# A graph layer on one core: another order of loads, normalisation on ScalarE, adds on VectorE, and other banks for block 1's second layer

**Trace summary.** The page is one execution under the profiler, slowest core; times in us unless marked ns, Lnnn a source line. Parts: engine busy times, 40 slices in busy tenths (PEclk is TensorE's granted clock), DMA queues, the critical chain, the costliest instruction groups (busy, mean ns, idle before and its releaser), DMA issues.

```text
span 2026.8 us, 46174 instructions
## 1 busy us (share of the span) xinstructions
PE 1975.7 (97%) x14584; PEld 1752.0 (86%) x14585; DVE 1620.2 (80%) x2412; ACT 1170.4 (58%) x1847; POOL 836.3 (41%) x828
## 2 busy tenths in 40 slices
PE   5899999999999999999999999999999999999979
PEld 4788888888888888888888888888888888888868
DVE  9788788788788878878888887887887888788775
ACT  4565565556556556656655655655665565565544
POOL 4444444444444444434444444443444444444310
PEclk8899999999999999999999999999999999999979
DMA  7456555445444444544544444444454444444322
GB/s 180 104 105 110 96 100 96 83 83 97 89 83 95 90 84 87 96 85 87 95 87 83 92 94 83 92 92 85 85 95 89 83 97 90 83 89 95 67 63 81
DMA packets 396737, 186.03 MB, mean 92 GB/s; under 512 B 363684, under 2 KB 375024, under 8 KB 396722
## 3 DMA queue, kind: packets, MB, share of 16 engines
q1 hardware_dynamic: 362962, 99.03, 27.1%
q0 software_dynamic: 31104, 84.98, 18.7%
q10 hardware_dynamic: 2656, 1.84, 0.4%
HBM read 177.95 MB, written 5.19 MB: 90 GB/s over the span
## 4 chain that ended last, share of the span: by engine, by line
PE 95%; DVE 2%; SPq 1%; ACT 1%; issue 1%; DMA 0%; DVEq 0%; ACTq 0%
PE psM L448 16%; PE psM L449 15%; PE psM L450 15%; PE psH L433 11%; PE psH L435 11%; PE psH L434 11%; PE psT L433 4%; PE psT L435 4%; PE psT L434 4%; PE psA L463 2%; PE psT L463 1%; DVE xh L891 1%; DMA xh<-in_x_dram 0%; DVE acc L990 0%; SPq L278 0%
## 5 line engine op out<-in xcount | busy, mean ns | idle before, releaser
L371 POOL DMA_INDIRECT hg<-h_rows,idx_now x648 | 784.3, 1210 | 285.2 <-issue 157.6
L448 PE MATMUL psM<-w2e_hi,hid_hi 128*128 128x256 f32 x2580 | 733.9, 284 | 8.0 <-DVE pre L758 8.0
L449 PE MATMUL psM<-w2e_lo,hid_hi 128*128 128x256 f32 x2580 | 725.3, 281 | 0.0
L450 PE MATMUL psM<-w2e_hi,hid_lo 128*128 128x256 f32 x2580 | 725.2, 281 | 0.0
L604 ACT ACTIVATE msg<-pre 128x512 f32<-128x512 f32 x322 | 203.8, 633 | 680.5 <-DVE pre L758 680.5
L448 PEld LDWEIGHTS psM<-w2e_hi,hid_hi 128*128 128x128 f32 x2580 | 487.9, 189 | 25.5 <-issue 21.7
L449 PEld LDWEIGHTS psM<-w2e_lo,hid_hi 128*128 128x128 f32 x2580 | 487.9, 189 | 3.4
L450 PEld LDWEIGHTS psM<-w2e_hi,hid_lo 128*128 128x128 f32 x2580 | 488.0, 189 | 0.0
L758 DVE TENSOR_TENSOR pre<-psM,hg 128x512 f32<-128x512 f32 x322 | 221.9, 690 | 251.7 <-PE psM L450 251.2
L768 DVE TENSOR_TENSOR msg<-msg 128x1024 f32<-128x1024 f32 x324 | 392.1, 1210 | 30.5 <-ACT msg L604 2.3
L433 PE MATMUL psH<-eT_hi,w1e_hi 128*128 128x512 f32 x972 | 387.5, 399 | 13.4 <-DVE eT_lo L733 12.9
(11 more groups left out here) (120 smaller groups left out, 1984.5 us busy)
## 6 DMA issues: line engine op xcount, KB each, us to landing
e_in<-in_edge_attr_dram SPq DMA_DIRECT2D x644, 128.0 KB, 3.8
hg<-h_rows,idx_now POOLq DMA_INDIRECT x648, 4.2
h_rows<-h_sb SPq DMA_DIRECT2D x5, 512.0 KB, 3.0
h_sb<-xh SPq DMA_DIRECT2D x16, 160.0 KB, 5.2
out_dram<-pre SPq DMA_DIRECT2D x9, 256.0 KB, 2.1
xh<-in_x_dram SPq DMA_DIRECT2D x4, 512.0 KB, 7.0
hg<-in_x_dram SPq DMA_DIRECT2D x4, 512.0 KB, 4.3
hg<-in_L_gnn_We_dram ACTq DMA_DIRECT2D x4, 128.0 KB, 2.7
```

Of the source, the lines that this page charges most:

```text
L371: pool.indirect_dma_start(out=hg[par][:, j, :], out_offset=None, in_=htab, in_offset=bass.IndirectOffsetOnAxis(ap=idx_now[par][:, j:j + 1] ...
L448: nc.tensor.matmul(ps, hid_hi[par][:, k, c], hi[:, k, :], start=(k == 0), stop=False)
L449: nc.tensor.matmul(ps, hid_hi[par][:, k, c], lo[:, k, :], start=False, stop=False)
L450: last = nc.tensor.matmul(ps, hid_lo[par][:, k, c], hi[:, k, :], start=False, stop=(k == KH - 1))
```

**Starting point.**

| | before |
|---|---|
| median of 3 runs | 2029.21 us (2028.44 to 2029.98) |
| the profiled execution, its own time | 2028.67 us |
| its span in the trace | 2026.8 us |
| TensorE matmuls (PE) busy | 1975.7 us, 97% |
| VectorE (DVE) busy | 1620.2 us, 80% |
| ScalarE (ACT) busy | 1170.4 us, 58% |
| GpSimd (POOL) busy | 836.3 us, 41% |
| PE's share of the chain that ended last | 95% |

**Task.**

```python
h = relu(layernorm(x))                       # x: 2500 nodes x 256
e = relu(edge_attr @ We1 + be1) @ We2 + be2  # 82500 edges x 256, hidden layer of 512
msg = relu(h[src] + e)
agg = segment_sum(msg, dst, 2500)            # dst is sorted
out = relu(((1 + eps) * h + agg) @ Wn1 + bn1) @ Wn2 + bn2
return x + out
```

**Change tried.** GpSimd clears the padding, and the first load of indices no longer waits for it. The loads come in another order: x ahead of the source indices, block 1's edges between pieces of x, We2 on ScalarE's queue, the node layer's biases near the end. VectorE makes the low part of We1. Node groups 2, 3, 0 and 1 are normalised and clipped by ScalarE, one activation for each 128 nodes, group 4 by VectorE, which also adds be2 to all five. The source indices are transposed after block 1's first layer. Block 1's second layer is written to psT[1] and psT[2], which are also the banks of the sums, so the first AGG waits for block 1's PRE. The first turn of the loop is unrolled. (1 + eps) is multiplied in at the end by VectorE.

```diff
...
-        psA = [psT[1][:, 0:PIECES * FQ].rearrange("p (c f) -> p c f", c=PIECES), bank("psA", [P, PIECES, FQ])]
-        src_banks = [psM[q][:, :, :].rearrange("p a b -> p (a b)") for q in range(2)]
-        dst_banks = [psT[k][:, :] for k in range(KF)]
+        psT.append(bank("psT_sums", [P, EB]))
+        psA = [t[:, 0:PIECES * FQ].rearrange("p (c f) -> p c f", c=PIECES) for t in psT[1:3]]
+        psM_early = [t[:, :].rearrange("p (a b) -> p a b", a=2) for t in psT[1:3]]
+        dst_banks = [psT[k][:, :] for k in range(2)]
+        src_banks = [psT[k][:, :] for k in range(1, 3)]
...
-            sp.dma_start(dst_i[:, 0, :], dst[0:P * EB].rearrange("(s e) -> s e", e=EB)).then_inc(dst_in, 16)
-            sp.dma_start(dst_i[0:last, 1, :],
-                         dst[P * EB:(BLOCKS - 1) * EB].rearrange("(s e) -> s e", e=EB)).then_inc(dst_in, 16)
-            sp.dma_start(last_row(dst_i)[:, SKIP:Q, :],
-                         dst[EDGES - LEFT:EDGES].rearrange("(o s e) -> o s e", o=1, e=SL)).then_inc(dst_in, 16)
...
+            def indices(table, of, done):
+                sp.dma_start(table[:, 0, :], of[0:P * EB].rearrange("(s e) -> s e", e=EB)).then_inc(done, 16)
+                sp.wait_ge(pads_done, 3)
+                sp.dma_start(table[0:last, 1, :],
+                             of[P * EB:(BLOCKS - 1) * EB].rearrange("(s e) -> s e", e=EB)).then_inc(done, 16)
...
+            indices(dst_i, dst, dst_in)
+            sp.dma_start(last_row(dst_i)[:, SKIP:Q, :],
+                         dst[EDGES - LEFT:EDGES].rearrange("(o s e) -> o s e", o=1, e=SL)).then_inc(dst_in, 16)
             load(0, 0)
-            sp.dma_start(src_i[:, 0, :], src[0:P * EB].rearrange("(s e) -> s e", e=EB)).then_inc(src_in, 16)
-            sp.dma_start(src_i[0:last, 1, :],
-                         src[P * EB:(BLOCKS - 1) * EB].rearrange("(s e) -> s e", e=EB)).then_inc(src_in, 16)
+            x_rows(0)
+            x_rows(1)
+            load(1, EB)
+            x_rows(2)
+            x_rows(3)
+            x_rows(4)
+            sp.dma_start(xh[0:TAILN, WIN - 1, :], x[FULLN:NODES, :]).then_inc(x_in[GROUPS - 1], 16)
+            indices(src_i, src, src_in)
...
-            for g in [2, 3, 0, 1, 4]:
-                if g < DVE_GROUPS:
-                    sp.wait_ge(h_dve, g + 1)
-                else:
-                    sp.wait_ge(h_pool, g - DVE_GROUPS + 1)
+            for n, g in enumerate((DVE_GROUP, *ACT_GROUPS)):
+                sp.wait_ge(h_dve, n + 1)
...
+            nc.gpsimd.memset(dst_i[:, 1, :], -1).then_inc(pads_done, 1)
+            nc.gpsimd.memset(src_i[:, 1, :], 0).then_inc(pads_done, 1)
+            nc.gpsimd.memset(xh[:, WIN - 1, :], 0.0).then_inc(pads_done, 1)
...
-            w_lo(0, hg[0], KF, *w1["e"])
...
-            pool.wait_ge(small_in, 80)
-            for g in range(DVE_GROUPS, GROUPS):
-                pool.wait_ge(relu_act, g - DVE_GROUPS + 1)
-                nc.gpsimd.tensor_tensor(
-                    h_sb[:, g * J:(g + 1) * J, :], xh[:, g * J:(g + 1) * J, :],
-                    b2["e"][:, :].rearrange("p (o f) -> p o f", o=1).to_broadcast([P, J, F]),
-                    ALU.add).then_inc(h_pool, 1)
+            nc.gpsimd.memset(acc[:, :, :], 0.0).then_inc(acc_zero, 1)
             pool.wait_ge(src_cols, 2)
-            pool.wait_ge(wlo_done, 2)
-            pool.wait_ge(htab_out, 16 * GROUPS)
+            pool.wait_ge(w1lo_done, 1)
+            pool.wait_ge(wlo_done, 1)
...
-                    ps = psM[j // 2][:, j % 2, :]
+                        pe.wait_ge(pre_done, 2 * (b - 1 if prev is None else prev) + 1 + j // 2)
+                    ps = to[j // 2][:, j % 2, :]
...
+            pe.wait_ge(w1lo_done, 1)
+            M1(0, 0, "e", first=True)
+            M1(1, 1, "e")
+            pe.wait_ge(dst_cols, 2)
             index_T(src_f, src_banks, src_float, src_T)
             pe.wait_ge(wlo_done, 1)
-            M1(0, 0, "e", first=True)
-            M1(1, 1, "e")
-            pe.wait_ge(wlo_done, 2)
+            M2(0, 0, "e", first=True)
+            M1(2, 0, "e")
             pe.wait_ge(src_cols, 2)
-            M2(0, 0, "e", first=True)
-            M1(2, 0, "e")
-            M2(1, 1, "e")
+            M2(1, 1, "e", first=True, to=psM_early)
             pe.wait_ge(wrow_in, 16)
-            more = further(0)
-            AGG(0, 0)
-            AGGX(0, 0, more)
             any_more = pe.alloc_register("pe_any_further_window")
-            with pe.Fori(0, LOOP) as i:
+            def two(i, first=False):
                 b = 2 * i + 3
+                if first:
...
+                M2(b - 1, 0, "e", prev=0 if first else None)
+                if first:
+                    pe.wait_ge(pre_done, 4)
+                    AGG(0, 0)
+                    AGGX(0, 0, more)
...
+            act.dma_start(staged(hg[1], KH), We2.rearrange("(k p) h -> p k h", p=P)).then_inc(W2_IN, 16)
...
+            def NORM(g):
+                for t in range(g * J, (g + 1) * J):
+                    last = nc.scalar.activation(xh[:, t, :], xh[:, t, :], ACT.Relu, bias=shift[:, t:t + 1],
+                                                scale=rstd[:, t:t + 1])
+                last.then_inc(relu_act, 1)
...
-            index_cols(src_banks, src_col, src_T, src_cols)
             w_hi(W2_IN, 1, hg[1], KH, w2["e"][0])
-            act.wait_ge(small_in, 80)
-            HIDDEN(0, 0, "e", first=2, chunks=(0, 1, 2))
+            act.wait_ge(small_in, 48)
+            HIDDEN(0, 0, "e", first=2, chunks=(0,))
+            E_HI(1, 1, first=True)
+            HIDDEN(0, 0, "e", first=2, chunks=(1, 2, 3))
             act.wait_ge(ln_var, 1)
             nc.scalar.activation(std0[:, :], var_e[:, :], ACT.Sqrt).then_inc(ln_sqrt, 1)
-            HIDDEN(0, 0, "e", first=2, chunks=(3,))
-            E_HI(1, 1, first=True)
-            for g in range(DVE_GROUPS, GROUPS):
-                RELU(g)
-            HIDDEN(1, 1, "e", first=1, chunks=(0, 1))
-            for g in range(DVE_GROUPS):
-                RELU(g)
-            HIDDEN(1, 1, "e", first=1, chunks=(2, 3))
+            act.wait_ge(rstd_done, 2)
+            NORM(ACT_GROUPS[0])
+            NORM(ACT_GROUPS[1])
+            index_cols(src_banks, src_col, src_T, src_cols)
             E_HI(2, 0)
-            act.wait_ge(eps_done, 1)
-            for g in range(3):
-                ACC_INIT(g)
+            NORM(ACT_GROUPS[2])
+            HIDDEN(1, 1, "e", first=1, chunks=(0,))
+            NORM(ACT_GROUPS[3])
+            HIDDEN(1, 1, "e", first=1, chunks=(1, 2, 3))
             E_HI(3, 1)
+            act.wait_ge(h_dve, 1)
+            a = xh[:, DVE_GROUP * J:, :]
+            nc.scalar.activation(a, a, ACT.Relu).then_inc(relu_act, 1)
             HIDDEN(2, 0, "e")
             MSG_HI(0, 0)
-            for g in range(3, GROUPS):
-                ACC_INIT(g)
             MSG_HI(1, 1)
-            with act.Fori(0, LOOP) as i:
+            for b in (3, 4):
+                E_HI(b + 1, (b + 1) % 2)
+                HIDDEN(b, b % 2, "e")
+                if b == 3:
+                    act.wait_ge(agg_done, 1)
+                MSG_HI(b - 1, (b - 1) % 2)
...
+            biases(bn1, bn2, "n", late_in)
...
+            TR(0, 0, 0)
             nc.vector.tensor_reduce(lim_f[:, :, 0:1], dst_i[:, :, :], AX.X, ALU.min)
             chain(nc.vector.tensor_reduce(lim_f[:, :, 1:2], dst_f[:, :, :], AX.X, ALU.max))
+            dve.wait_ge(whi_done, 1)
+            nc.vector.tensor_tensor(w1["e"][1][:, :, :], staged(hg[0], KF), w1["e"][0][:, :, :].bitcast(F32),
+                                    ALU.subtract).then_inc(w1lo_done, 1)
+            E_LO(0, 0, first=True)
...
-            TR(0, 0, 0)
-            dve.wait_ge(src_in, 48)
-            index_float(src_f, src_i).then_inc(src_float, 1)
...
-                    E_LO(0, 0, first=True)
+                if g == 1:
+                    TR(1, 0, 1)
+                if g == 2:
+                    E_LO(1, 1, first=True)
...
-            TR(1, 0, 1)
+            dve.wait_ge(src_in, 48)
+            index_float(src_f, src_i).then_inc(src_float, 1)
             dve.wait_ge(ln_sqrt, 1)
             chain(nc.vector.reciprocal(std1[:, :], std0[:, :]))
             chain(nc.vector.tensor_tensor(std1[:, :], std1[:, :], var_e[:, :], ALU.mult))
             chain(nc.vector.tensor_tensor(std1[:, :], std1[:, :], std0[:, :], ALU.add))
             chain(nc.vector.tensor_scalar(std2[:, :], std1[:, :], 0.5, None, ALU.mult))
             nc.vector.reciprocal(rstd[:, :], std2[:, :]).then_inc(rstd_done, 1)
-            dve.wait_ge(small_in, 80)
+            dve.wait_ge(rstd_done, 1)
+            nc.vector.scalar_tensor_tensor(shift[:, :], mv[:, :, 0], -1.0, rstd[:, :], ALU.mult, ALU.mult
+                                           ).then_inc(rstd_done, 1)
+            for t in range(DVE_GROUP * J, WIN):
+                last = nc.vector.tensor_scalar(xh[:, t, :], xh[:, t, :], mv[:, t, 0:1], rstd[:, t:t + 1],
```

(212 more changed lines are left out.)

**Outcome.** The edit hardly moved the run time (-0.31%).

| | before | after |
|---|---|---|
| median | 2029.22 us (12 runs, 2027.37 to 2031.2) | 2022.90 us (12 runs, 2020.73 to 2025.01) |
| ratio after to before | | 0.9969, 95% interval 0.9961 to 0.9976 |
| profiled execution, its span | 2028.67, 2026.8 us | 2025.01, 2022.8 us |
| PE, DVE, ACT, POOL busy | 1975.7, 1620.2, 1170.4, 836.3 us | 1973.0, 1617.7, 1167.3, 826.0 us |

The kernel is 6.3 us faster, where 14 were forecast. The execution that was profiled after the change is the slowest of its twelve, so the two spans differ by 4.0 us only.

The account below looks back on a forecast made before the run. TensorE was taken to bound the kernel nearly everywhere, with gains from its stretches before 80 us kept to the end. Terms 6 + 8 + 2 - 2 = 14 us took 2029.2 to 2015 us, range 2009 to 2022 for 8 in 10.

Parts of the forecast that it names:

- the forecast's three gains: In the beginning: node table and gathers 6 us earlier, block 1's second layer 8 us, earlier start 2 us.
- The node table 6 us earlier: Normalisation spread over ScalarE and VectorE: last add of be2 near 42 us instead of 47.8, gathers about 6 us forward.
- 16 activations of 0.35 us each: ScalarE's share of the normalisation: estimated at half of its 0.69 us for twice the columns.
- 8 us from block 1's second layer: In banks of its own it runs while the gathers are on their way; about 8 us leave TensorE's path to block 3.
- 2 us from the earlier start: At the start, the first transposition and the weights' low part come earlier, gaining 2 us.
- 2 us off for VectorE's order: VectorE takes GpSimd's adds, and block 4's first layer waits for a conversion behind block 1's message; 2 us lost.
- no gap from 80 us on: TensorE has no gap from 80 us on; the change alters nothing in the loop and keeps earlier gains to the end.
- The forecast's own counter-case: Beginning: VectorE becomes the limit, gathers no earlier, competing loads delay the first block; near 2034 us; slower given 0.04.

Follow-up runs that it names:

- a third edit: Against the change, GpSimd's low part of We2 also waits for VectorE's low part of block 0's edges; with both other edits 2015.45 us, ratio 0.9937.

**Why the forecast had the direction right and the size wrong.**

The main cause of the measured gain is the second layer of block 1 in banks of its own. With it alone put back into the common banks the kernel took 2027.96 us against 2022.90: 5.1 of the 6.3 us. There TensorE stood idle 8.06 us for block 0's PRE (the add of the gathered rows, which frees those banks) and began block 3 at 71.0 us; with the change it goes on and begins block 3 at 62.3 us. Before the change it was 75.3. The rest of the change netted nothing that can be measured (0.9997 of the time before, interval 0.9988 to 1.0007), since two of its parts took back what the others could give. So the direction came right through one of the forecast's three gains; the other two did not come.

Step by step, as the forecast put it:

- *The node table 6 us earlier, since ScalarE shares the normalisation.* This step failed. The last add of be2 ended at 51.25 us, 3.5 later than before, and the first gather was issued at 54.93 us, 0.6 later. From rstd (the reciprocal deviations, on which the normalisation waits) to that last add it is 12.2 us, where it was 16.3: 4 us were won. But rstd was ready only at 39.0 us, where it was 31.5: 7.5 us were lost at the start, which the forecast left out of its sum. The experiments show two causes of the delay. The clearing of acc, moved behind block 0's hidden parts, ran on GpSimd from 32.7 to 37.1 us and held VectorE's add of 128x20 numbers for 3.99 us (0.18 with the clearing early). And the load of We2 on ScalarE's queue competes with that of block 0's edges, for which VectorE idled 5.0 us before the first transposition: that began at 12.6 to 13.7 us in three traces with this load there and at 10.5 with it moved. With the clearing early the kernel took 2019.89 us, with We2 behind two pieces of x 2019.96, with both (and a third edit that moved nothing) 2015.45; rstd was then ready at 32.1 us and the last add ended at 44.3. It was not ready earlier than before although the first transposition then began at 10.3 us instead of 14.4, since VectorE now has more to do behind it, among it two reductions of the indices (2.4 us, before the change done ahead of it) and the low part of We1 (1.2 us). Another order of these was not tried.
- *16 activations of 0.35 us each.* The term was mis-sized: eight follow one another in 4.06 us, 0.51 each. To halve the time for twice the columns was the mistake, since not all of it goes with the columns. The Trainium skill, "ScalarE: Activation LUTs", section "Rules for kernel authors", gives about 0.3 us for each ACTIVATE and 0.83 ns an element; an estimate from that page for 256 elements is 0.51 us, and the trace agrees.
- *8 us from block 1's second layer.* The mechanism was right, the size was 5.1 us. Block 3 begins 8.8 us earlier than with the common banks, but TensorE then meets the waits of the last point.
- *2 us from the earlier start.* This step failed: the first product began at 21.9 us, 2.5 later than before (19.4). The first transposition did begin 0.65 us earlier (13.74 against 14.39). But VectorE made the low part of We1 only from 17.24 us on, where GpSimd had begun it at 7.88, and the low part of the edges behind it took 3.36 us beside GpSimd's low part of We2, where it takes 1.2 alone.
- *2 us off for VectorE's order.* The waits are there but longer, 1.56 us before block 4's first layer and 2.87 us before the sums of block 2. Behind the second the granted clock was 0.50 from 85.5 to 91 us, and the products of block 3's second layer followed one another every 0.21 us (the lower level) where before it was 0.12 us (full clock): the layer lasted 8.2 us instead of 5.7.

One more loss stood in no term. The forecast took TensorE to have no gap from 80 us on, but before the change it was busy for only 109 of the 127 us from 1900 us to the end. From the last sums of the loop to the end of the span it is 120.1 us in that trace and 121.0 to 121.6 in the five others. There ScalarE now issues the two loads of the node layer's biases as well, just ahead of the last block's hidden values: the issuing takes 3.4 us instead of 2.7, and VectorE waits 0.92 us for the first hidden values instead of 0.18. No run put these loads back, so what they cost is not shown.

The forecast's own counter-case had VectorE as the limit of the beginning, gathers that start no earlier, and loads that compete with the second weights, and ended near 2034 us. All three were seen (VectorE busy for 19.6 of the 20 us from 20 to 40 us, the gathers 0.6 us later, 5.0 us of waiting for block 0's edges), and the kernel was still faster, by the other banks. The forecast's rows of VectorE began at 33 us: what stands ahead of the normalisation, and the instructions that the change moves beside it, had no price.

That GpSimd holds VectorE up is seen in five pairs here: the clearing of 4.4 us stretched a 128x20 add to 3.99 us and a 128x128 comparison to 4.41, the low part of We2 stretched a subtraction to 3.36 us and a conversion and a shift of 128x4 to 2.34 and 2.37. The other way round, GpSimd's index copy took 1.21 us beside VectorE's adds of be2, 0.18 before. The trace before the change had VectorE held up too: the same comparison took 3.73 us beside the clearing, and the masking of the 128x1024 destination indices 2.55 us beside GpSimd's low part of We1 (0.29 and 0.69 us in the trace of the change). The Trainium skill says the same in "SBUF — State Buffer", section "Who interferes with whom": the two engines share a pair of ports, which one instruction holds to its end, and copies, casts and tensor_scalar may need it, as may an operation with two inputs in SBUF when GpSimd reads. The traces agree with it, also where it sees no contention: the aggregation of the statistics (31.66 to 33.09 us) ran into the clearing (from 32.66) and took its usual 1.43 us.

**What to carry to other kernels.**

When a change frees an engine, price what moves beside it too: a clearing that cost nothing at the start cost 3.0 us under a chain of small VectorE instructions. A load that is put on an idle queue is not free if another queue's load, which something waits for, is on its way; here 512 KB cost 2.9 us. To check a forecast for an opening phase, first ask when its first step starts, then how long it is.

**What the runs showed of the hardware that was not expected.**

- How small VectorE's instruction is doesn't matter: one over 128x4 numbers waited 2.34 us for a GpSimd subtraction to end, and it stands in the profile as busy.
- When GpSimd's subtraction came just behind one VectorE instruction instead of beside it, the delay passed on to the next one (2.34 and 2.37 us, where the one beside it had taken 3.36 instead of 1.22).
- The clearing early and We2 behind x gave 7.5 us together and 5.9 added up from the single runs; the intervals of the single ones, about 3 us to either side, don't tell whether that is more than scatter.
